# 16-head attention stage of a four-stage block: new static orders for TensorE, VectorE and ScalarE, and 82 fewer matmuls with unread output

## The diff under test

The TensorE, VectorE and ScalarE orders of the attention are written out anew, piece by piece, and the order of the quads (which sets who gets which pair of banks) with them. All eight max quads of batches 0 and 1 are issued before the first exp quad; batch 2's and 3's maxima fall among later exp quads, and `pv` pieces are split by key third and placed between quads. Router pieces of batches 0 and 1 go earlier and between quads. The three unread matmuls at each quad are gone (26 quads, 78 matmuls), and of the 16 ahead of the stage 12 stay. The first two score matmuls of a quad wait for its first pair of banks alone; the wait for the second pair stands behind them. The MLP's down projections keep their place ahead of the stage, and `max_of` on VectorE is split into its two halves. The arithmetic of the outputs is the same.

```diff
@@ -225,12 +225,10 @@
 
 
 
-        quads = [("max", 0, j) for j in range(TB)]
-        for b in range(NB):
-            for t in range(TR):
-                quads.append(("exp", b, t))
-                if b + 1 < NB and t < 2:
-                    quads += [("max", b + 1, 2 * t), ("max", b + 1, 2 * t + 1)]
+        quads = [("max", 0, 0), ("max", 0, 1), ("max", 0, 2), ("max", 0, 3), ("max", 1, 0), ("max", 1, 1), ("max", 1, 2),
+                 ("max", 1, 3), ("exp", 0, 0), ("exp", 0, 1), ("exp", 0, 2), ("max", 2, 0), ("max", 2, 1), ("max", 2, 2),
+                 ("max", 2, 3), ("max", 3, 0), ("exp", 1, 0), ("exp", 1, 1), ("exp", 1, 2), ("max", 3, 1), ("exp", 2, 0),
+                 ("max", 3, 2), ("exp", 2, 1), ("max", 3, 3), ("exp", 2, 2), ("exp", 3, 0), ("exp", 3, 1), ("exp", 3, 2)]
         quad_no = {q: n for n, q in enumerate(quads)}
         pairs = [wide[:, 0:2, :], wide[:, 2:4, :], duo[:]]
 
...
 
-            for b in range(NB):
+            def copy_h(b):
                 copy_hT(2 * NB + b, hT[:, b % 2, :])
-                copy_q(b)
 
             def copy_comb(b):
...
+            copy_h(0)
+            copy_q(0)
+            copy_h(1)
+            copy_h(2)
+            copy_q(1)
+            copy_h(3)
+            copy_q(2)
             copy_comb(0)
...
+            expT(0, 0, 0)
+            expT(0, 0, 1)
+            copy_q(3)
+            expT(0, 1, 0)
+            expT(0, 1, 1)
+            expT(0, 2, 0)
+            expT(0, 2, 1)
+            recip(0, 0)
+            copy_comb(1)
+            recip(0, 1)
+            expT(1, 0, 0)
+            expT(1, 0, 1)
+            expT(1, 1, 0)
+            expT(1, 1, 1)
+            expT(1, 2, 0)
+            expT(1, 2, 1)
+            copy_comb(2)
+            recip(1, 0)
+            router(0, 0)
+            expT(2, 0, 0)
+            router(0, 1)
+            expT(2, 0, 1)
+            recip(1, 1)
+            router(0, 2)
+            expT(2, 1, 0)
+            expT(2, 1, 1)
+            expT(2, 2, 0)
+            expT(2, 2, 1)
+            copy_comb(3)
+            recip(2, 0)
+            router(1, 0)
+            router(1, 1)
+            expT(3, 0, 0)
+            router(1, 2)
+            recip(2, 1)
+            expT(3, 0, 1)
+            expT(3, 1, 0)
+            expT(3, 1, 1)
+            expT(3, 2, 0)
+            expT(3, 2, 1)
+            recip(3, 0)
+            recip(3, 1)
+            router(2, 0)
...
-            for b in range(NB):
+
+            def down(b):
                 pe.wait_ge(hidb_ready, NF * (b + 1))
...
-            def pairs_free(n):
-
+            def first_pair_free(n):
+
+                if n == 1:
+                    pe.wait_ge(dn_ready, NB)
                 if n >= 2:
                     pe.wait_ge(*emptied(2 * n - 3))
-                    keep_busy(pairs[2 * n % 3], 3)
+
+            def second_pair_free(n):
+
                 if n >= 1:
                     pe.wait_ge(*emptied(2 * n - 2))
 
@@ -848,13 +876,13 @@
                 n = quad_no["max", b, j]
                 if n == 0:
                     pe.wait_ge(mneg_ready, 1)
-                if n == 1:
-                    pe.wait_ge(dn_ready, NB)
                 if j == 0:
                     pe.wait_ge(q_ready, b + 1)
-                pairs_free(n)
+                first_pair_free(n)
                 o = [pair("max", b, j, g // 2)[:, g % 2, 0:GC] for g in range(NG)]
                 for g in range(NG):
+                    if g == NG // 2:
+                        second_pair_free(n)
                     pe.matmul(o[g].rearrange("p (l k) -> p l k", l=HG), identb[:],
                               mneg[:, j, None, :].broadcast_to([P, HG, KS]), start=True, stop=False)
                 for g in range(NG):
@@ -875,10 +903,13 @@
 
                 if t == 0:
                     pe.wait_ge(combT_ready, b + 1)
-                pairs_free(quad_no["exp", b, t])
+                n = quad_no["exp", b, t]
+                first_pair_free(n)
                 w = HCH[NG * t][1]
                 o = [pair("exp", b, t, g // 2)[0:w, g % 2, :] for g in range(NG)]
                 for g in range(NG):
+                    if g == NG // 2:
+                        second_pair_free(n)
                     pe.matmul(o[g], pick[0:KROWS].rearrange("p h k -> p (h k)")[:, g * GC:(g + 1) * GC][:, keys(t)],
                               combT[0:KROWS, b % 2, :], start=True, stop=False)
                 for g in range(NG):
...
+            for b in range(NB):
+                down(b)
             pe.wait_ge(pick_made, 1)
-            keep_busy(wide[:, 0:2, :], 16)
-            for b in range(NB):
-                turn_h(b)
-                query(b)
-                quad_max(0, b)
+            keep_busy(wide[:, 0:2, :], 12)
+            turn_h(0)
+            query(0)
+            quad_max(0, 0)
+            turn_h(1)
+            quad_max(0, 1)
+            query(1)
+            quad_max(0, 2)
+            turn_h(2)
+            quad_max(0, 3)
+            query(2)
+            quad_max(1, 0)
+            quad_max(1, 1)
+            turn_h(3)
+            quad_max(1, 2)
             turn_max(0)
-            for b in range(NB - 1):
-                quad_exp(b, 0)
-                if b >= 1:
-                    for t in range(TR):
-                        pv(b - 1, 0, t)
-                quad_max(b + 1, 0)
-                quad_max(b + 1, 1)
-                if b >= 1:
-                    for t in range(TR):
-                        pv(b - 1, 1, t)
-                if b >= 2:
-                    router(b - 2, 2)
-                quad_exp(b, 1)
-                quad_max(b + 1, 2)
-                if b >= 1:
-                    wo(b - 1)
-                quad_max(b + 1, 3)
-                quad_exp(b, 2)
-                turn_max(b + 1)
-                if b >= 1:
-                    router(b - 1, 0)
-                    router(b - 1, 1)
+            quad_max(1, 3)
+            quad_exp(0, 0)
+            query(3)
+            quad_exp(0, 1)
+            pv(0, 0, 0)
+            quad_exp(0, 2)
+            pv(0, 0, 1)
+            quad_max(2, 0)
+            turn_max(1)
+            pv(0, 0, 2)
+            quad_max(2, 1)
+            quad_max(2, 2)
+            pv(0, 1, 0)
+            pv(0, 1, 1)
+            quad_max(2, 3)
+            pv(0, 1, 2)
+            quad_max(3, 0)
+            quad_exp(1, 0)
+            wo(0)
+            quad_exp(1, 1)
+            pv(1, 0, 0)
+            quad_exp(1, 2)
+            pv(1, 0, 1)
+            turn_max(2)
+            quad_max(3, 1)
+            pv(1, 0, 2)
+            router(0, 0)
+            quad_exp(2, 0)
+            router(0, 1)
+            quad_max(3, 2)
+            pv(1, 1, 0)
+            pv(1, 1, 1)
+            pv(1, 1, 2)
+            quad_exp(2, 1)
+            router(0, 2)
+            quad_max(3, 3)
+            wo(1)
+            quad_exp(2, 2)
+            pv(2, 0, 0)
...
-            def max_of(b, j):
-
-                dve.wait_ge(sC_psum, TB * b + j + 1)
-                for i in range(2):
-                    dve.tensor_reduce(mC[:, b % 2, j, i * 2 * HG:(i + 1) * 2 * HG].rearrange("p (g l) -> p g l", g=2),
-                                      pair("max", b, j, i)[:, :, 0:GC].rearrange("p g (l k) -> p g l k", l=HG),
-                                      AX.X, ALU.max).then_inc(max_ready, 1)
-
-            for b in range(NB + 1):
-                if b < NB:
-                    dve.wait_ge(dn_psum, b + 1)
-                    dve.tensor_tensor(dn[:, b % 2], bank[2 + b % 2][:].rearrange("p (j d) -> p j d", j=TB),
-                                      wdmul[:, None, :].broadcast_to([P, TB, D]), ALU.mult).then_inc(dn_ready, 1)
-                    dve.wait_ge(dn_ready, b + 1)
-                    link(dve.tensor_tensor(xb(b), xb(b), dn[:, b % 2], ALU.add))
-                    stats(2 * NB + b)
-                if b >= 1:
-                    normalise(2 * NB + b - 1, h[:, (b - 1) % 2])
-                if b >= 3:
-                    max_of(0, b - 3)
-            for j in range(NB - 2, TB):
-                max_of(0, j)
-
+            def max_of(b, j, i):
+
+                if i == 0:
+                    dve.wait_ge(sC_psum, TB * b + j + 1)
+                dve.tensor_reduce(mC[:, b % 2, j, i * 2 * HG:(i + 1) * 2 * HG].rearrange("p (g l) -> p g l", g=2),
+                                  pair("max", b, j, i)[:, :, 0:GC].rearrange("p g (l k) -> p g l k", l=HG),
+                                  AX.X, ALU.max).then_inc(max_ready, 1)
+
+            def scale_down(b):
+
+                dve.wait_ge(dn_psum, b + 1)
+                dve.tensor_tensor(dn[:, b % 2], bank[2 + b % 2][:].rearrange("p (j d) -> p j d", j=TB),
+                                  wdmul[:, None, :].broadcast_to([P, TB, D]), ALU.mult).then_inc(dn_ready, 1)
+                dve.wait_ge(dn_ready, b + 1)
+                link(dve.tensor_tensor(xb(b), xb(b), dn[:, b % 2], ALU.add))
+
+            def attn_norm(b):
+
```

(170 more changed lines are left out.)

## The computation

```python
def _L1_xattn_ref(query, key, value, mask, W_q, W_k, W_v, W_o):   # 16 heads of 8, 77 keys
    Q = _split(query @ W_q.T); K = _split(key @ W_k.T); V = _split(value @ W_v.T)
    scores = jnp.einsum('bhqd,bhkd->bhqk', Q, K) / jnp.sqrt(jnp.float32(D_K))
    scores = jnp.where(mask, -jnp.inf, scores)
    attn_w = jax.nn.softmax(scores, axis=-1)
    out = jnp.einsum('bhqk,bhkd->bhqd', attn_w, V)
    return merged(out) @ W_o.T
...
    x = x + jnp.tanh(g_xattn[0]) * _L0_xattn_ref(ctx_1024, _layernorm(x, axis=-1), L0_xattn_W_b)
    x = x + jnp.tanh(g_ffn[0]) * _L0_ffn_ref(_layernorm(x, axis=-1), ...)      # int8 fake-quant gated MLP
    x = x + jnp.tanh(g_xattn[1]) * _L1_xattn_ref(_layernorm(x, axis=-1), ctx_1024, ctx_1024, mask, ...)
    x = x + jnp.tanh(g_ffn[1]) * _L1_ffn_ref(_layernorm(x, axis=-1), ...)      # router, 8 experts, top 2
    return x
```

## Where the time went without the edit

| what | value |
|---|---|
| median of 3 runs | 390.47 us (388.93 to 391.07) |
| the profiled execution's own time | 387.97 us |
| its span | 386.2 us |
| granted TensorE clock, mean | 0.832 |
| busy: PE, weight loads, DVE, ACT, POOL | 277.8, 192.0, 214.0, 125.7, 114.1 us |
| first maximum of the attention starts (DVE) | 99.75 us |
| `wo(3)` on PE, last product of the attention | 241.12 to 243.20 us |
| PE busy between 100 and 250 us | 120.9 of 150 us |
| first expert matmuls on PE | 244.11 us |

### Profiler output for the unedited kernel

The page is one execution under the profiler, slowest core; times in us unless marked ns, Lnnn a source line. Parts: engine busy times, 40 slices in busy tenths (PEclk is TensorE's granted clock), DMA queues, the critical chain, the costliest instruction groups (busy, mean ns, idle before and its releaser), DMA issues.

```text
span 386.2 us, 6363 instructions
## 1 busy us (share of the span) xinstructions
PE 277.8 (72%) x2091; PEld 192.0 (50%) x2091; DVE 214.0 (55%) x727; ACT 125.7 (33%) x286; POOL 114.1 (30%) x248
## 2 busy tenths in 40 slices
PE   7658447458659989788858876854956598999920
PEld 7657321143323333343333334754955498989910
DVE  5995948797732405616751873880662444445415
ACT  4334264261232252232233324212221244544410
POOL 4042237017400000200064070364127443434420
PEclk9996855558987999969998886776688599999985
DMA  7000017993400000000001017516331395765027
GB/s 217 22 2 0 3 6 264 348 357 90 89 0 0 2 0 2 0 2 2 0 15 49 2 53 246 171 42 200 100 117 59 122 279 187 215 195 158 30 76 250
DMA packets 31342, 38.34 MB, mean 99 GB/s; under 512 B 8606, under 2 KB 22421, under 8 KB 31311
## 3 DMA queue, kind: packets, MB, share of 16 engines
q1 hardware_dynamic: 24000, 22.02, 19.8%
q0 software_dynamic: 4160, 13.98, 10.3%
q10 hardware_dynamic: 3151, 1.96, 1.6%
HBM read 22.76 MB, written 15.47 MB: 99 GB/s over the span
## 4 chain that ended last, share of the span: by engine, by line
PE 44%; DVE 25%; issue 9%; ACT 8%; another core or an unknown queue 5%; POOL 4%; DMA 4%; SPq 1%; POOLq 0%; DVEq 0%; ACTq 0%
PE wide L1009 11%; DVE mC L1274 2%; PE bank L1018 2%; PE duo L1018 2%; PE bank L906 2%; PE wide L882 2%; PE bank L903 2%; DVE st L1066 2%; DMA space<-expert_out 2%; ACT space L570 2%; PE wide L886 2%; DVE space L1457 2%; DVE space L1255 1%; DMA xs<-in_x 1%
## 5 line engine op out<-in xcount | busy, mean ns | idle before, releaser
L1009 PE MATMUL wide<-space,w1r 128*128 128x128 f32 x468 | 65.5, 295 | 0.0
L1009 PEld LDWEIGHTS wide<-space,w1r 128*128 128x128 f32 x468 | 62.1, 211 | 0.1
L441 POOL DMA_INDIRECT expert_out<-space x39 | 38.2, 981 | 49.0 <-ACT space L648 46.3
L1453 DVE SCALAR_TENSOR_TENSOR space<-space,wide 128x384 f32<-128x384 f32 x39 | 21.6, 553 | 53.1 <-ACT space L641 46.8
L382 POOL TENSOR_SCALAR rvp<-mv 128x4 f32<-128x4 f32 x10 | 2.8, 277 | 146.4 <-DVE mv L1069 146.0
L430 POOL DMA_INDIRECT expert_rows<-pay,slot x32 | 31.0, 970 | 36.6 <-DVE slot L1385 27.0
L1274 DVE TENSOR_REDUCE mC<-wide 128x8 f32<-128x616 f32 x22 | 16.9, 792 | 22.3 <-PE duo L862 14.7
L1018 PE MATMUL bank<-w_s,space 128*128 x120 | 19.7, 307 | 13.0 <-DVE space L1457 9.2
L570 ACT ACTIVATE space<-wide 103x512 f32<-103x512 f32 (+1 forms) x32 | 17.0, 601 | 34.6 <-PE wide L886 22.2
L641 ACT ACTIVATE space<-wide 128x384 f32<-128x384 f32 x39 | 19.1, 490 | 16.9 <-PE wide L1009 8.8
L1018 PEld LDWEIGHTS bank<-w_s,space 128*128 128x128 f32 x120 | 16.9, 213 | 14.3 <-issue 14.3
(11 more groups left out here) (248 smaller groups left out, 567.3 us busy)
## 6 DMA issues: line engine op xcount, KB each, us to landing
w1r<-in_w1T SPq DMA_DIRECT2D x39, 352.0 KB
expert_rows<-blank POOLq DMA_DIRECT2D x2, 3240.0 KB, 17.0
expert_rows<-blank POOLq DMA_DIRECT2D x1, 2808.0 KB, 27.6
space<-expert_rows SPq DMA_DIRECT2D x39, 72.0 KB
xs<-in_x SPq DMA_DIRECT2D x4, 256.0 KB, 4.7
w_s<-in_w2T SPq DMA_DIRECT2D x2, 512.0 KB, 5.4
space<-expert_out SPq DMA_DIRECT2D x4, 256.0 KB, 6.1
space<-expert_out ACTq DMA_DIRECT2D x4, 256.0 KB, 5.0
```

Of the source, the lines that this page charges most:

```text
L441: pool.indirect_dma_start(planes, bass.IndirectOffsetOnAxis(ap=mpay[:, i % XRING, D:D + 1].bitcast(I32), axis=0), my[:, i % XRING, :], Non ...
L1009: ins = pe.matmul(wide[:, 2 * (i % 2) + g, c * P:(c + 1) * P], w1r[:, i % RING, g * F + F0[c]:g * F + F0[c] + P], mhT[:, i % 2, :])
L1453: link(dve.scalar_tensor_tensor(out=msil[:, i % 2], in0=mth[:, i % 2], scalar=1.0, in1=wide[:, 2 * (i % 2), 0:NF * P].rearrange("p (c t) - ...
```

## Timing with the edit

Run time went down by 8.9%.

The changed kernel takes 355.47 us (median of 10 runs, 353.73 to 357.73) against 390.77 us for the kernel before (10 runs beside it). The ratio is 0.9107, with a 95% interval of 0.9074 to 0.9139: about 35 us faster. The forecast was 376.5 us with a range of 364 to 391 us; the direction was right and the size far too small. In the experiments that follow, medians are of all runs and ratios of the fast ones alone, since the chip has a slower state that a run can fall into.

The account below looks back on a forecast made before the run. TensorE and the emptying of three PSUM bank pairs were taken to set the attention's pace. 390.5 - 11 (unread matmuls) - 8 (idle time filled) + 5 (clock) = 376.5 us, range 364 to 391 us.

Parts of the forecast that it names:

- What bounds the stage: Attention, 99.75 to 243.2 us: TensorE sets the pace together with the emptying of the three pairs of PSUM banks.
- Two thirds of the unread matmuls stand on the chain, 11 us: At the attention's quads: an estimated two thirds of 26 groups are on the chain, 17 x 0.66 = 11 us saved.
- The new order can fill 8 of the 29 us of idle time: TensorE idle, 100 to 250 us: maxima a batch ahead and waiting for the first pair alone save 8 us.
- I charge 5 us for the clock: Attention without unread matmuls: some stretches will resemble one with 6.65 of 10 us busy and clock 0.67; 5 us added.
- The split wait: Attention quads: the first half no longer waits for the second pair of banks; counted within the 8 us of idle time.
- The strongest way to the other side: Attention: emptying sets the pace, waits remain, clock 0.67 in a third; 25 us more less 17, about 398 us; slower 0.15.
- The experts' loop behind is unchanged in work and starts earlier by what the attention saves: Experts' loop after the attention: same work, starting earlier by the attention's saving; no term of its own in the sum.

## Afterwards

### Why the forecast had the right side and missed the size

**The main cause.** The new order of the instructions made the kernel faster; the missing matmuls are the small part, and help only in that order. With the unread matmuls out and the wait for the second pair of banks moved behind the first two products, but everything in the old order, the kernel took 386.6 us (0.9894 of the time before); the changed kernel, which differs from it by the order alone but for four matmuls ahead of the stage, took 355.5 us (0.9107). Taken so, the order is worth 31 us of the 35. In steps from the old order to the new: the head of the stage 6.8 us; the products with V behind their own batch's exp quads instead of a batch later, together with the output products and the router pieces, which moved with them, 9.5 us; the maxima a batch ahead 14.4 us. (By the stage lengths in the traces the first two are 12.5 and 5.3 us, so how these 16 to 18 us are shared is not settled.) The wait for the second pair is worth another 7.8 us, and taking the unread matmuls out of the old order cost 3.6 us: 3.6 - 7.8 - 6.8 - 9.5 - 14.4 = -34.9 us. The sum closes because each step was taken on top of the one before; in another sequence the parts would be cut differently.

What the order filled is seen in what TensorE waited for. In the old order without unread matmuls it was idle for 35.7 us of the stage: 11.6 us for a pair of banks to be emptied, 10.6 us for the router's LayerNorm, transposes and one-hot results, 4.6 us for the maxima to be split and transposed, and 8.9 us for other things. In the changed kernel these were 4.3, 5.4, 0 and 5.1 us.

**The step that failed.** The forecast subtracted 11 us for the unread matmuls and 8 us for the new order with the split wait. The second is the term that failed. With the unread matmuls taken out first, in the old order, they count +3.6 us and the order with the split wait -38.5 us (30.7 and 7.8). With the order changed first, the kernel that keeps them at the quads is 27.4 us faster than the one before, and taking them out gives 7.5 us more. By either way the order with the split wait is worth 27 to 38 us where 8 were forecast. The 5 us charged for the clock have no measurement of their own; what the clock cost or gave back lies inside these numbers.

**What bounds the stage** was, by the forecast, TensorE together with the emptying of the three pairs of PSUM banks. That is a part of it. With the reductions of the maxima cut from 0.79 to 0.32 us the old order lost 8.9 us, and waits for a pair made up 11.6 of its 35.7 idle us. Nearly as much, 10.6 us, were waits for router results that stood in the list with nothing behind which to hide them. For the useful 828 matmuls TensorE is busy for 99 us of a stage of 114 us in the changed kernel; in the old order without unread ones it was 111 us of 147.

**"Two thirds of the unread matmuls stand on the chain, 11 us."** This term was too large: taking them out gave 7.5 us in the new order, and in the old order it had the other sign. The rows showed two quads and one group, 0.66 us long; the whole chain of that trace has 9 of the 26 groups in it, 8.0 us, and not 17 groups. Nor does a group's time on the chain come off when it goes, for most groups stand in front of a wait for a reduction or an exponential, which then only becomes longer. With them taken out alone the kernel took 394.1 us on a base of 390.5 (ratio 1.0093, 1.0042 to 1.0145), slower: idle time rose by 14.4 us, and the remaining 828 matmuls took 110.1 us instead of 95.9, at a mean granted clock of 0.83 in the stage against 0.90. With them put back into the new order it was 7.5 us more than without. What they cost is set by the order around them. The two traces side by side would have misled as well: TensorE's busy time in the stage fell by 19.8 us, close to the 23.1 us that the unread matmuls had, and only the run that takes them out alone shows that they were not the bulk of the gain.

**"The new order can fill 8 of the 29 us of idle time."** This is the term that was most undersized. It was set without working it out, though the lists allow it. In the old order the exp quads of batch 0 run at one in 8 to 10 us, alternating with two max quads that wait for them and for each other, while no product with V is there to issue. Before the first of them TensorE stood for 2.66 us until the maxima of batch 0 were split; in the changed kernel the maxima of batch 1 are issued there. The order took 20.9 us of idle time out of the stage measured from its twin without unread matmuls (35.7 to 14.8 us). And there idle time counts twice: as the gaps closed, the same 828 matmuls needed 99.1 us instead of 111.3. Against the kernel before this second half is no gain, for its 828 useful matmuls took 95.9 us with the unread ones between them; the new order merely does without these.

**"I charge 5 us for the clock."** The fear behind it came true where the old order stayed: without unread matmuls the stretches from 110 to 140 us had TensorE busy for 5.3, 6.7 and 7.1 us of 10 and a granted clock of 0.83, 0.83 and 0.53, and in the whole stage the useful matmuls took 14 us longer, far more than the 5 us charged. (Busy time alone does not order these three: the busiest has the lowest clock.) The new order did not come to look like that. It had 9.3 to 9.5 us busy of 10 there, at a granted clock of 1.00, with no unread matmul. The charge should have hung on how dense TensorE's list becomes, not on whether the unread matmuls are there; over the whole stage the clock stayed equal (0.89 against 0.90).

**The split wait** had no term of its own: it was mentioned together with the 8 us. Moved alone in the old order it gave 7.8 us, since at a quad that waits for its second pair two products, 0.4 to 0.7 us together in the trace, can now be issued in the wait.

**The strongest way to the other side**, the waits stay and the clock falls, 398 us, is near what the removal of the unread matmuls does by itself, 394.1 us: TensorE's waits grew by 14.4 us and the clock fell. That the figure is so near is partly luck, for the 17 us that it subtracts are derived nowhere, and the lower clock cost the useful matmuls 14 us and not 25. It did not come about in the changed kernel because the order removed the waits.

**"The experts' loop behind is unchanged in work and starts earlier by what the attention saves"** held: from the end of the attention's last product to the end of the span it took 143.0 us before and 143.4 us after.

Not settled: whether the emptying of the banks weighs less in the new order than in the old (the cut of the reductions gave 5.3 and 8.9 us, within each other's intervals), by which way the shorter reductions helped, through the pairs or through the splitting of the maxima; and what the moved router pieces are worth by themselves, which no kernel isolated (the waits for them fell from 10.6 to 5.4 us).

### What to carry to other kernels

Matmuls issued only to keep TensorE busy mark the places where its list has no other work; their price or worth can't be read from their time on the chain, since they stand in waits. Look there first for useful work that doesn't depend on the banks being emptied: here products of the same batch, split into thirds, and an independent pass run a batch ahead, and do the same for the pieces that wait for results of other engines, here the router's. When gaps are left bare, count what the clock costs as well as the idle time, and put a wait for two buffers in two places if part of the work needs only one.

### What the runs showed of the hardware

The same 828 matmuls of the stage took 110.1 us of busy time with 43.7 us of gaps and a mean granted clock of 0.83 (old order, unread matmuls out), 99.1 us with 14.8 us of gaps and 0.89 (changed kernel), and 95.9 us with 29.2 us of gaps, 78 unread matmuls among them and 0.90 (kernel before). A single longer wait went with the loss of the higher level: in the changed kernel the clock was granted at 1.00 from 90 to 170 us; after a wait of 2.67 us for a LayerNorm result that ended at 172.46 us a group of eight products with V or with ones took 1.08 us where it had taken 0.61 to 0.64, and the full speed was back at 182.5 us, after 10 us in which TensorE was mostly busy. The kernel before has the same sequence: a wait of 2.66 us ended at 113.43 us, the clock was granted at 0.50 until 120 us and at 1.00 again from 121 us. With the maxima not ahead the wait at that place was 2.03 us, and the quad behind it ran at full speed. That the wait was the cause is read from the sequence; no run took it away. By stretches of 10 us, the changed kernel:

```profile
170.00:180.00 10.00, 6.76 (x45) 4.14 (x46) 5.47 (x16) 2.73 (x6) 7.16 (x12) 0.61 0.13 41
180.00:190.00 10.00, 9.60 (x63) 3.57 (x61) 5.84 (x40) 5.71 (x13) 2.59 (x3) 0.88 0.06 22
```
